# A decay table built from a factored time axis, and buffer fills moved to a later stage

## The diff under test

The exponent is linear in time, so with t = 32*i + j each exponential is a product of a factor of `i` (8 values, `far`) and one of `j` (32 values, `near`). The states go on the partitions (64 for each channel half, after a transpose), VectorE forms the exponents, ScalarE takes two exponentials, and TensorE sums over the 64 states: 256 matmuls, one for each channel, with 64 x 8 weights against 64 x 32 columns in float32. Four large matmuls ahead of them set the accumulators to zero and add `D` at t = 0. The table goes from PSUM to SBUF in two copies and is stored with four transfers of 128-byte pieces, the zeros in front of it with one more. The residual is loaded in eight parts, and the tile statistics are counted inside this block, four parts before the table is copied and four behind. The empty rows of `sorted_rows` are written in the linear attention stage. The four scatters of zero rows into `results` are issued without a wait between them.

```diff
-        x_loaded = sem("x_loaded")
+        x_loaded = [sem(f"x_loaded{n}") for n in range(NT // 8)]
...
-        def stats(src, twice=False, counted=True):
+        def stats(src, twice=False):
...
-                    if not counted:
-                        with dve.Fori(0, NT // 8) as i:
-                            for t in range(8):
-                                dve.bn_stats(bn6[:, ds(i * 8 + t, 1), :], src[:, ds(i * 8 + t, 1), :])
...
+        SI, SJ = 8, SEQ // 8
+        QUAD = P // 4
+        rows_of = ((2, xs1), (1, xs3))
         with ExitStack() as st:
-            aexp = sb("aexp", [P, CB * NSTATE], stack=st)
-            cbp = sb("cbp", [P, CB * NSTATE], stack=st)
-            esb = sb("esb", [P, 2 * CB, SEQ], stack=st)
-            ksb = sb("ksb", [P, CB, P + SEQ], stack=st)
-            rows_of = ((2, xs1), (1, xs3))
-            pad = [sb(f"pad{n}", [P, 8, D + 2], stack=st) for n in range(2)]
-            pad_key = sb("pad_key", [P, 1], I32, stack=st)
+            cbp = sb("k_cbp", [P, P], stack=st)
+            rate = sb("k_rate", [P, P], stack=st)
+            gain = sb("k_gain", [P, P], stack=st)
+            far = sb("k_far", [P, P, SI], stack=st)
+            near = sb("k_near", [P, P, SJ], stack=st)
+            at_row = sb("k_at_row", [P, 4, QUAD], stack=st)
+            at_col = sb("k_at_col", [P, CB, QUAD, SJ], stack=st)
+            fold = sb("k_fold", [P, QUAD], stack=st)
+            ksb = sb("k_sb", [P, 2 * CB, 512], stack=st)
+            k_zero = sb("k_zero", [P, CB, P], stack=st)
             k_ones = sb("k_ones", [3 * NH, SEQ], BF16, stack=st)
+            spare_key = sb("spare_key", [P, 4], I32, stack=st)
+            spare_row = sb("spare_row", [P, D], stack=st)
+            ps_t = bank("k_ps_t", st, 2)
+            ps_k = bank("k_ps_k", st, 2 * CB)
             ps_b = bank("ps_b", st)
-            with pool.loop_block(NSTATE // 2) as block:
-                a0 = n_act[0]
-                k_neg = n_chain[0] + 3
-                @block.scalar
-                def _(act):
-                    act_done(act.activation(aexp[:, :], c("alog"), ACT.Exp))
-                    act.wait_ge(chained, k_neg)
-                    with act.Fori(0, NSTATE // 2) as i:
-                        for n in range(2 * CB):
-                            act.wait_ge(*s_k.last(i, n + 1))
-                            act.activation(esb[:, n, :], c("tvec"), ACT.Exp,
-                                           scale=aexp[:, ds(i * 2 + (n // CB + n % CB * NSTATE), 1)]).then_inc(s_e.sem, 1)
+            with nc.Block() as block:
+                c0 = n_chain[0]
                 @block.vector
                 def _(dve):
-                    link(dve, dve.memset(ksb[:, :, :], 0.0))
                     link(dve, dve.tensor_tensor(cbp[:, :], c("bp"), c("cp"), ALU.mult))
-                    dve.wait_ge(acted, a0 + 1)
-                    link(dve, dve.tensor_scalar(aexp[:, :], aexp[:, :], -1.0, None, ALU.mult))
-                    with dve.Fori(0, NSTATE // 2) as i:
-                        for n in range(2 * CB):
-                            b = n % CB
-                            dve.wait_ge(*s_k.now(i, n + 1 - CB))
-                            dve.wait_ge(*s_e.now(i, n + 1))
-                            dve.scalar_tensor_tensor(ksb[:, b, P:], esb[:, n, :],
-                                                     cbp[:, ds(i * 2 + (n // CB + b * NSTATE), 1)],
-                                                     ksb[:, b, P:], ALU.mult, ALU.add).then_inc(s_k.sem, 1)
-                    dve.wait_ge(*s_k.now(NSTATE // 2 - 1, 2 * CB))
-                    link(dve, dve.tensor_tensor(ksb[:, :, P], ksb[:, :, P], c("dp"), ALU.add))
-                    dve.wait_ge(peed, n_pe[0] + 1)
-                    link(dve, dve.tensor_copy(spread[:, :, :].rearrange("p b d -> p (b d)"), ps_b[:, 0, :]))
+                    link(dve, dve.memset(at_row[:, :, :], 0.0))
+                    link(dve, dve.memset(at_col[:, :, :, :], 0.0))
+                    link(dve, dve.tensor_reduce(at_row[:, :, 0], ident.rearrange("p (q g) -> p g q", g=4), AX, ALU.add))
+                    link(dve, dve.tensor_reduce(fold[:, :], ident.rearrange("p (q g) -> p q g", g=4), AX, ALU.add))
+                    for b in range(CB):
+                        link(dve, dve.tensor_scalar(at_col[:, b, :, 0], fold[:, :], c("dp", b, 1), None, ALU.mult))
+                    dve.wait_ge(k_turned, 2)
+                    dve.tensor_copy(gain[:, :], ps_t[:, 1, 0:P]).then_inc(k_gained, 1)
+                    dve.wait_ge(k_rated, 1)
+                    rates = rate[:, :].unsqueeze(2)
+                    dve.tensor_tensor(far[:, :, :], rates.to_broadcast([P, P, SI]),
+                                      c("tvec").rearrange("p (i j) -> p i j", j=SJ)[:, :, 0].unsqueeze(1).to_broadcast([P, P, SI]),
+                                      ALU.mult).then_inc(k_spaced, 1)
+                    dve.tensor_tensor(near[:, :, :], rates.to_broadcast([P, P, SJ]),
+                                      c("tvec", 0, SJ).unsqueeze(1).to_broadcast([P, P, SJ]), ALU.mult).then_inc(k_spaced, 1)
+                    dve.wait_ge(k_decayed, 1)
+                    dve.wait_ge(k_gained, 1)
+                    dve.tensor_tensor(far[:, :, :], far[:, :, :], gain[:, :].unsqueeze(2).to_broadcast([P, P, SI]), ALU.mult
+                                      ).then_inc(k_gained, 1)
+                    for n in range(NT // 8):
+                        if n == NT // 16:
+                            dve.wait_ge(k_summed, 1)
+                            dve.tensor_copy(ksb[:, CB:2 * CB, :], ps_k[:, CB:2 * CB, :]).then_inc(k_kept, 1)
+                            dve.wait_ge(peed, n_pe[0] + 1)
+                            link(dve, dve.tensor_copy(spread[:, :, :].rearrange("p b d -> p (b d)"), ps_b[:, 0, :]))
+                        dve.wait_ge(x_loaded[n], 16)
+                        for t in range(8 * n, 8 * n + 8):
+                            dve.bn_stats(bn6[:, t, :], x_res[:, t, :])
                 @block.tensor
                 def _(pe):
+                    pe.transpose(ps_t[:, 0, 0:P], c("alog"), ident).then_inc(k_turned, 1)
+                    pe.wait_ge(chained, c0 + 1)
+                    pe.transpose(ps_t[:, 1, 0:P], cbp[:, :], ident).then_inc(k_turned, 1)
                     for name, n in SPREAD.items():
                         ins = pe.matmul(ps_b[:, 0, n * D:(n + 1) * D], c("ones"), c(name), start=True, stop=True)
                     pe_done(ins)
+                    pe.wait_ge(chained, c0 + 5 + CB)
+                    half = at_col[:, :, :, :].rearrange("p b (h q) j -> p (b h) (q j)", h=2)
+                    for n in range(2 * CB):
+                        pe.matmul(ps_k[:, n, :], at_row[:, :, :].rearrange("p g i -> p (g i)"), half[:, n, :],
+                                  start=True, stop=True)
+                    pe.wait_ge(k_decayed, 2)
+                    pe.wait_ge(k_gained, 2)
+                    for q in range(QUAD):
+                        for g in range(4):
+                            for b in range(CB):
+                                rows = slice(NSTATE * b, NSTATE * (b + 1))
+                                n, col = 2 * b + q // (QUAD // 2), q % (QUAD // 2) * SJ
+                                ins = pe.matmul(ps_k[QUAD * g:QUAD * g + SI, n, col:col + SJ], far[rows, 4 * q + g, :],
+                                                near[rows, 4 * q + g, :], start=False, stop=True, skip_group_check=True)
+                    ins.then_inc(k_summed, 1)
+                @block.scalar
+                def _(act):
+                    act.wait_ge(k_turned, 1)
+                    act.activation(rate[:, :], ps_t[:, 0, 0:P], ACT.Exp).then_inc(k_rated, 1)
+                    act.wait_ge(k_spaced, 1)
+                    act.activation(far[:, :, :], far[:, :, :], ACT.Exp, scale=-1.0).then_inc(k_decayed, 1)
+                    act.wait_ge(k_spaced, 2)
+                    act.activation(near[:, :, :], near[:, :, :], ACT.Exp, scale=-1.0).then_inc(k_decayed, 1)
+                    act.wait_ge(k_summed, 1)
+                    act.activation(ksb[:, 0:CB, :], ps_k[:, 0:CB, :], ACT.Copy).then_inc(k_kept, 1)
                 @block.gpsimd
                 def _(gp):
-                    for n, (choices, _) in enumerate(rows_of):
-                        gp.memset(pad[n][:, :, 0:D + 1], 0.0)
-                        gp.memset(pad[n][:, :, D + 1:D + 2], float(spare_of(choices)))
-                    gp.tensor_scalar(pad_key[:, :], c("token", 0, 1), float(spare_of(2)), None, ALU.add)
+                    gp.memset(k_zero[:, :, :], 0.0)
+                    gp.memset(spare_row[:, :], 0.0)
+                    gp.tensor_scalar(spare_key[:, :], c("token", 0, 4), float(spare_of(2)), None, ALU.add)
                     gp.memset(k_ones[:, :], 1.0)
                     gp.memset(idle[:, :], 0.0).then_inc(padded, 1)
                     gp.wait_ge(padded, 1)
```

(49 more changed lines are left out.)

## The computation

```python
eA = jnp.exp(-jnp.exp(A_log))             # 256 x 64
def step(s, ut):
    s = s * eA[None] + ut[..., None] * B_p[None]
    yt = jnp.sum(s * C_p[None], axis=-1) + ut * D_p[None]
    return (s, yt)
```

```python
attn = jnp.einsum('btd,bsd->bts', elu(q) + 1, elu(k * gate) + 1) * tril
out = jnp.einsum('bts,bsd->btd', attn, v) / (row sums of attn + 1e-6)
```

## Baseline

| what | value |
|---|---|
| median of three runs | 3824.82 us |
| profiled execution: its time, its span | 3824.99 us, 3823.2 us |
| TensorE matmul busy in the span | 2702.9 us (71%) |
| VectorE busy | 2455.6 us (64%) |
| ScalarE busy | 1770.6 us (46%) |
| GpSimd busy | 651.4 us (17%) |
| TensorE, 17 to 72 us | 0.03 us busy |
| VectorE, ScalarE, 17 to 72 us | 53.04, 54.17 us busy |
| all compute engines, 72 to 93 us | 1.32 us busy (VectorE) |
| DMA, 72 to 93 us | 210 GB/s |

### One profiled run, no edit

One profiled execution on the slowest core, in us unless ns is written; L12 is line 12 of the kernel. 1 busy time (PEld: TensorE's weight loads), 2 busy tenths in 40 slices (PEclk: granted clock), 3 DMA queues, 4 the chain that ended last, 5 costly groups with the idle time before them and its releaser, 6 DMA issues. The chain is left out here.

```text
span 3823.2 us, 82319 instructions
## 1 busy us (share of the span) xinstructions
PE 2702.9 (71%) x21527; PEld 1988.7 (52%) x21527; DVE 2455.6 (64%) x6571; ACT 1770.6 (46%) x4634; POOL 651.4 (17%) x943
## 2 busy tenths in 40 slices
PE   0444776999988577899246999987554999984171
PEld 0233463349877455899124777776431555544160
DVE  5762878238787322577566777755886888866266
ACT  5330631334364233566134676762242777762243
POOL 0000100000000355667000000000210000001673
PEclk9987978999997677899688999987796999995595
DMA  9049200100001010222495455510066555420123
GB/s 224 8 109 262 75 16 8 33 25 0 0 1 50 23 33 32 59 66 66 117 291 69 66 68 67 70 17 0 0 220 136 65 69 68 64 44 28 46 78 98
DMA packets 348794, 264.81 MB, mean 69 GB/s; under 512 B 20504, under 2 KB 331208, under 8 KB 348040
## 3 DMA queue, kind: packets, MB, share of 16 engines
q1 hardware_dynamic: 326944, 227.12, 29.3%
q0 software_dynamic: 12928, 26.70, 2.1%
q10 hardware_dynamic: 8704, 8.39, 0.7%
HBM read 145.70 MB, written 114.86 MB: 68 GB/s over the span
## 5 line engine op out<-in xcount | busy, mean ns | idle before, releaser
L2129 PE MATMUL h_ps<-h_sk,h_sq 128*128 128x256 bf16 (+1 forms) x2048 | 407.1, 267 | 115.6 <-DMA h_vb<-v_ones 99.5
L2144 PE MATMUL h_ps<-h_sq,h_sk 128*128 128x256 bf16 (+1 forms) x2048 | 392.5, 261 | 32.4 <-issue 14.6
L2061 DVE TENSOR_REDUCE h_mx<-h_ps 128x2 f32<-128x512 f32 x512 | 334.1, 685 | 83.0 <-PE h_ps L2129 65.1
L2233 ACT ACTIVATE h_pt<-h_ps 128x512 f32<-128x512 f32 x512 | 286.9, 593 | 65.8 <-PE h_ps L2144 54.9
L2129 PEld LDWEIGHTS h_ps<-h_sk,h_sq 128*128 128x128 bf16 x2048 | 174.1, 99 | 255.1 <-issue 125.2
L1472 POOL TENSOR_TENSOR idle<-idle 128x1 f32<-128x1 f32 x400 | 103.5, 259 | 1020.0 <-ACT e_row L1536 889.5
L2230 ACT ACTIVATE h_pt<-h_ps 128x256 f32<-128x256 f32 x512 | 196.7, 384 | 107.3 <-PE h_ps L2147 105.3
L2111 POOL TENSOR_TENSOR h_mpart<-h_mrest,h_mpart 16x256 bf16<-16x256 f32 x64 | 42.4, 663 | 1194.1 <-ACT h_mpart L2259 1194.1
L2159 PE MATMUL h_ps_o<-h_pt,h_vb 128*9 128x256 f32 (+1 forms) x4096 | 243.7, 356 | 0.9 <-ACT h_pt L2233 0.5
L2144 PEld LDWEIGHTS h_ps<-h_sq,h_sk 128*128 128x128 bf16 x2048 | 198.0, 98 | 76.7 <-ACT h_pt L2233 18.6
L1671 POOL DMA_INDIRECT results<-e_y,e_ykey x208 | 221.6, 1066 | 71.9 <-issue 69.4
(11 more groups left out here) (408 smaller groups left out, 6527.2 us busy)
## 6 DMA issues: line engine op xcount, KB each, us to landing
h_sq<-q_stack SPq DMA_DIRECT2D x64, 384.0 KB
h_sk<-k_stack SPq DMA_DIRECT2D x64, 384.0 KB
sorted_rows<-pad SPq DMA_DIRECT2D x26, 520.0 KB
e_xt<-sorted_rows SPq DMA_DIRECT2D x52, 260.0 KB
e_got<-results SPq DMA_DIRECT2D x48, 256.0 KB, 4.7
q_stack<-p_parts SPq DMA_DIRECT2D x32, 384.0 KB, 3.0
k_stack<-p_parts SPq DMA_DIRECT2D x32, 384.0 KB, 3.7
v_ones<-p_v SPq DMA_DIRECT2D x32, 288.0 KB, 2.7
```

Of the source, the lines that this page charges most:

```text
L2061: dve.tensor_reduce(mx[:, h, :], sv, AX, ALU.max).then_inc(s["mx"].sem, 1)
L2129: ins = pe.matmul(o, sq[u][:, h, q * P:(q + 1) * P], sk[u][:, h, 0:nk], start=True, stop=not causal)
L2144: ins = pe.matmul(o[:, q0:], sk[u][:, h, t * P:(t + 1) * P], sq[u][:, h, q0:], start=True, stop=not causal)
L2233: act.activation(to, sv, ACT.Exp, scale=scale).then_inc(s["ex"].sem, 1)
```

## Timing with the edit

Faster: a run takes 1.6% less time than it did.

The changed kernel took 3764.04 us (median of 8 runs, 3759.04 to 3770.57), the kernel before beside it 3825.63 us (8 runs, 3817.74 to 3830.41): 61.6 us less, a ratio of 0.984 with a 95% interval of 0.9828 to 0.9852. The profiled execution took 3763.47 us with a span of 3761.7 us.

What follows compares the result with a forecast made beforehand. The prediction took serial stages as the bound, so the next stage's start counts: 29 + 30 (small matmuls) + 11 + 8 = 78 us instead of 128.17, 50 us earlier, the moved fill adding nothing; 3775 us, between 3756 and 3798.

Steps and rivals of the forecast that it cites:

- the term that was mis-sized: First block, TensorE: 256 small float32 matmuls with 32 columns, estimated at 120 ns each, about 30 us; called the doubtful term.
- the start: Beginning of the stage after the statistics: forecast at 78 us instead of 128.17 us, 50 us earlier.
- begin its sums near 29 us: First block: after the selections, 5 us of VectorE and 4 us of ScalarE's exponential, TensorE starts near 29 us.
- 11 us lay between the last sum and the roots: End of first block: copy and four remaining statistics parts (8 us), or the store in small pieces beside them, add 11 us.
- the roots took 8 us: Behind the first block: the chain of roots, from 120.20 to 128.17 us before the change, adds another 8 us.
- The fill fitted into the linear attention stage: Linear attention stage, about 130 us without transfers: room for some 75 us of fill, nothing added to the time.
- The forecast's sign of being wrong: First block: slower only if the small matmuls take over 110 us (430 ns each), giving about 3855 us; slower 0.03.
- partly low: First block, small matmuls: the clock was taken as partly low in estimating 120 ns for each with 32 columns.
- the copy with the remaining statistics, or the table's store beside them: End of first block: either the copy and four statistics parts (8 us) or the small-piece store beside them; 11 us added.

## Review

### Why the prediction was right, and the term that was mis-sized

The forecast was 3775 us (3756 to 3798), faster; measured were 3764.0 us. That the two lie only 11 us apart is in part luck: the start came 17.5 us earlier than forecast, and 6 us were lost behind it, which had not been forecast.

**The cause.** Before the change, two jobs ran side by side at the start: the fill of empty rows (75 us of issue) and the decay table by 128 multiply-adds (done at 72.5 us); the table's store, the statistics (17 us) and the roots (8 us) came behind the longer one, and the next stage began at 128.2 us. The change shortens both chains and hides the statistics, and the next stage begins at 60.7 us. Runs show that it takes both. With the fill moved and nothing else the kernel took 3801.5 us, 26.3 us less than before: the old table then ended the block. With the new table and the hidden statistics but the fill left at the start it took 3820.7 us, 7.1 us less: the fill ended it. Together the gain is 61.6 us, well above the sum of 33.4 us, since two jobs that run side by side release their time only when both are short.

**What was right.** TensorE could begin its sums near 29 us (29.45 measured); 11 us lay between the last sum and the roots (42.1 to 52.7 us, 10.6); the roots took 8 us (52.69 to 60.66). The fill fitted into the linear attention stage: its issue took 62 us of a stage whose norms span 130.0 us, 129.0 before.

**The term that was mis-sized.** The 256 small matmuls, two records each in the profile, were put at 120 ns each, about 30 us; they took 12.6 us, 49 ns each with the pauses. That is 17.4 us, nearly the whole distance between the 50 us forecast for the start and the 67.5 us measured. The step that failed is the price: it was taken over nearly whole (140 ns, put at 120) from a float32 matmul with 128 moving columns, in the stage of `b_tz`, to one with 32. That row, 70 ns a record, was a mean over both levels of the clock, and its loop already sends neighbours to four different strips of 32 output rows. Eight of its records at either level, in the kernel before (length, PE and PEld busy, granted clock, DMA share, GB/s):

```profile
250.64:251.07 0.43, 0.43 (x8) 0.25 (x4) 0.50 1.15 228
258.67:258.89 0.22, 0.22 (x8) 0.18 (x4) 1.00 1.13 196
```

At a granted clock of 0.50 that is 53 ns a record. A quarter of it, for a quarter of the columns, is 13 ns, an estimate from this row; the small matmuls took 10.7 ns a record at the same clock. Their loop alternates between the two halves of the input partitions as well. That such prices hold only where neighbours run side by side was shown by turning the loops so that neighbours shared strip, half and mostly accumulator bank: the same sums took 25.9 us instead of 12.6, 50.6 ns a record although each has 32 columns, and the kernel took 3778.0 us, 49.8 us less than before instead of 61.6. So the size forecast, 120 ns for a matmul of two records, was about that of matmuls one behind the other. The Trainium skill, "TensorEngine Tiling (Array Packing)", section "Tiling Modes", says that different tiles can load weights and multiply in parallel; the trace agrees, with 10.7 ns a record against 50.6 ns. The same page of the Trainium skill, section "Performance Considerations", puts the overhead of a matmul at some 60 cycles, so that one column costs as much as 60. At the granted clock of 0.50 in this stretch, which is the 1.2 GHz level, that would be 50 ns, an estimate from the page's figure; the trace agrees, with 50.6 ns for a record in one strip. Whether the matmuls or the weight loads between them set that pace is not shown.

The forecast's sign of being wrong was mis-sized too. It put the turn to a slower kernel at 110 us for the small matmuls; by its own sum the gain is used up at 80 us, since 29 + 80 + 11 + 8 is the 128 us at which the next stage began before.

**The clock.** The forecast had it partly low. The granted clock was 0.50, the lower level, in the whole stretch of the small matmuls (29 to 43 us):

```profile
21.00:25.00 4.00, 4.00 (x7) 1.47 (x5) 4.00 (x2) 1.06 (x1) 1.25 (x1) 1.00 1.15 325
25.00:29.00 4.00, 0.25 (x1) 0.00 (x0) 4.00 (x14) 3.22 (x1) 0.00 (x0) 0.78 1.18 304
29.00:43.00 14.00, 5.52 (x512) 4.84 (x512) 4.99 (x23) 1.31 (x2) 0.00 (x0) 0.50 0.24 60
```

It fell at 27 us, while TensorE had no work between the four large matmuls, which ended at 25.3 us, and the small ones. The profile holds no record of the clock ahead of 23.9 us and gives 1.00 there; the weight loads of the large matmuls speak against that. They took 0.34 us up to 23 us, as later at a granted clock of 0.50, and 0.19 us at 24 us, as later at 1.00:

```profile
22.88 0.34 PEld L470 LDWEIGHTS k_ps_k<-k_at_col,k_at_row 128*128 128x128 f32 x1 [0.52 <-issue]
...
24.23 0.19 PEld L470 LDWEIGHTS k_ps_k<-k_at_col,k_at_row 128*128 128x128 f32 x1 [0.24 <-issue]
...
69.45 0.34 PEld L590 LDWEIGHTS a_ps_u<-a_hT,pack 128*128 128x128 f32 x1 [0.52 <-issue]
...
73.98 0.19 PEld L590 LDWEIGHTS a_ps_u<-a_hT,pack 128*128 128x128 f32 x1 [0.24 <-issue]
```

**What ended the block.** The forecast named the copy with the remaining statistics, or the table's store beside them. It was the store: with the statistics taken out of the block VectorE sat idle for 9.5 us before the block ended at about 53 us, and SyncE waited 4.3 us for that store. The kernel then took 3785.8 us, 42.0 us less than before. The counting is hidden in full; put back behind the block it delays the start by 18.1 us.

**What stays open.** Later stages lost 6 us of the 67.5 us, where nothing had been forecast. In the profiled execution 8.4 us are lost in the stage that scatters the tokens into the sorted rows (268.7 us from its first row to the first load behind it, 260.3 before) and 1.8 us behind it, and 4.2 us are gained ahead of it. The moved fill alone is not the reason, for with the fill moved and nothing else that stage took 260.6 us and 0.8 us was lost in all. It is not always there with the new table either: 260.5 us with the matmuls strip by strip, 263.2 us with the fill at the start. By the medians all kernels with the new table lose 4 to 7 us behind the start, in no one stage; what they share beyond the table was not taken apart, and the time of one kernel spreads over some 12 us. The scatters of zero rows without a wait between them were not tried alone.

### What to carry to other kernels

Where two jobs run side by side ahead of a block's end, work out each chain to its end alone: shortening the longer gains only down to the other (27 us here of 67.5), and shortening both together gains far more than the two separate trials promise. Move bulk stores without a reader nearby to a stage that issues no DMA, and check in windows of that stage that its engines do as much with the DMA full as without. For many tiny matmuls, put neighbours in different output strips and input halves before counting cost per matmul: here this was 5.5 us of busy time against 25.9. Before taking a price from another row, look how its neighbours overlap, at which granted clock it ran and how many columns it had.

### What the runs showed of the hardware

- In the small matmuls TensorE paused for 2.4 us after every 128 records (the first time after 203), that is 256 instructions with the weight loads, while a record took 10.7 ns. The pauses grew to between 4.3 and 6.5 us while a fill kept the DMA engines full, and vanished when a record took 50.6 ns. They go with the arrival of the next instructions through DMA. In the stretch from 29 to 43 us one of the profile's instruction queues, with its line `q8 instruction: 4, 0.07, 1.9%` (packets, MB, share of 16 engines), moved four packets of 16 KB. They start at 31.5, 35.2, 38.7 and 42.5 us, each near the end of a burst of records, and take about 1 us; after each of the first three the records go on 1.3 to 1.4 us later. With the fill beside them the packets took 1.1 to 1.4 us, but started 1.6 to 3.9 us after the end of the burst. With a record of 50.6 ns they came every 6.3 us, and no pause showed. The Trainium skill, "Runtime: NRT & Kernel Launch", section "Instruction fetch mechanics", tells of refills in blocks of 256 instructions whose cost is mostly hidden; the block agrees with the trace, but here the pauses were 7.1 of 12.6 us.
- The store of the table in 128-byte pieces, 0.26 MB, moved some 33 GB/s and took about 9 us from the first issue (43.34 us) to the block's end; the same table with the zeros in front, as one transfer of 384 KB, landed 2.5 us after its issue in the kernel before.
- A fill at 161 GB/s, with the DMA engines busy for 95% of the time, did not slow VectorE or TensorE in the linear attention stage: 34.40 and 36.03 us busy in 40 us, 34.46 and 35.99 us in the next 40 us without it.
